# Smaller fetches of the feed-forward constants, and six transformer layers written out

## The diff under test

The seven columns of `fvb` become three tiles with a fetch and a semaphore each: `fvg` (Gelu biases, fetched in slot 10), `fvl` (gate-product biases, slot 15) and `fvo` (b2, slot 16). The fetch of the next layer's four weight groups goes from slot 16 to slot 17. In every slot SyncE does its `reload` ahead of its `spread` instead of after it. Layers 1 to 5 are a Python loop, so the hardware loop is gone, all layer numbers are constants, and `running` says what the type of the layer number said before.

```diff
@@ -531,7 +531,7 @@
         w1 = sb("lt_w1", [P, 2 * DI])
         w1h, w1l = sb("lt_w1h", [P, 2 * DI], FP32R), sb("lt_w1l", [P, 2 * DI], FP32R)
         w2 = sb("lt_w2", [P, 3 * P])
-        fva, fvb = sb("lt_fva", [P, 2]), sb("lt_fvb", [P, 7])
+        fva, fvo, fvl, fvg = [sb("lt_fv" + n, [P, k]) for n, k in (("a", 2), ("o", 2), ("l", 3), ("g", 3))]
         tab = sb("lt_tab", [P, DEPTH * 8 * DH])
 
         xc = sb("lt_xc", [P, T])
@@ -556,8 +556,8 @@
         rot, mask = res["rot"], res["mask"]
 
         whigh, wlow, w1high, w1low = [sem("lt_" + n) for n in ("whigh", "wlow", "w1high", "w1low")]
-        w1ld, w2ld, fvald, fvbld, qsld, tabd, ipad, ist = [sem("lt_" + n) for n in (
-            "w1ld", "w2ld", "fvald", "fvbld", "qsld", "tabd", "ipad", "ist")]
+        w1ld, w2ld, fvald, fvold, fvlld, fvgld, qsld, tabd, ipad, ist = [sem("lt_" + n) for n in (
+            "w1ld", "w2ld", "fvald", "fvold", "fvlld", "fvgld", "qsld", "tabd", "ipad", "ist")]
         wrld, wold = [[sem(f"lt_{n}{j}") for j in range(GJ)] for n in ("wrld", "wold")]
         qkp, sqd, rotd, padd, ssd, qkd, tT, tE = [[sem(f"lt_{n}{t}") for t in range(2)] for n in (
             "qkp", "sqd", "rotd", "padd", "ssd", "qkd", "tT", "tE")]
@@ -586,6 +586,10 @@
             src = d[name][bass.ds(layer, 1), :, o:o + n]
             sp.dma_start(dst[:, :], src.rearrange("a p n -> (a p) n")).then_inc(s, 16)
 
+        def running(layer):
+
+            return not isinstance(layer, int) or 0 < layer < DEPTH
+
         def high_group(act, layer, j):
 
             act.wait_ge(wrld[j], layer * 16 + 16)
@@ -600,7 +604,7 @@
         def high_up(act, layer):
 
             act.wait_ge(w1ld, layer * 16 + 16)
-            if not isinstance(layer, int):
+            if running(layer):
                 act.wait_ge(fa, layer * (3 * NP))
             nc.scalar.activation(w1h[:, :], w1[:, :], ACT.Copy).then_inc(w1high, 1)
 
@@ -624,7 +628,9 @@
                     load_output_group(sp, 0, j)
                 load_columns(sp, w2, "lt_w2", 0, 0, w2ld)
                 load_columns(sp, fva, "lt_fv", 0, 0, fvald)
-                load_columns(sp, fvb, "lt_fv", 0, 2, fvbld)
+                load_columns(sp, fvo, "lt_fv", 0, 2, fvold)
+                load_columns(sp, fvl, "lt_fv", 0, 3, fvlld)
+                load_columns(sp, fvg, "lt_fv", 0, 6, fvgld)
                 sp.wait_ge(ist, 16)
 
             @block.scalar
@@ -708,7 +714,7 @@
 
             for s in range(UL):
                 slot(0, s)
-            with eng.Fori(1, DEPTH) as layer:
+            for layer in range(1, DEPTH):
                 for s in range(UL):
                     slot(layer, s)
             for s in range(tail):
@@ -738,8 +744,8 @@
                         sp.dma_start(vw[64 * r:64 * r + 64, k, :, :], windows).then_inc(vld[k], 16)
 
                 def reload(layer, s):
-                    later = not (isinstance(layer, int) and layer == 0)
-                    if s == 16:
+                    later = running(layer)
+                    if s == 17:
                         for j in range(GJ):
                             sp.wait_ge(wlow, layer * GJ + (j + 1))
                             load_group(sp, layer + 1, j)
@@ -752,18 +758,24 @@
                     if later and s == 8:
                         sp.wait_ge(fn2, layer * NP)
                         load_columns(sp, fva, "lt_fv", layer, 0, fvald)
+                    if later and s == 10:
+                        sp.wait_ge(fgd, layer * (3 * NP))
+                        load_columns(sp, fvg, "lt_fv", layer, 6, fvgld)
+                    if later and s == 15:
+                        sp.wait_ge(fhd, layer * (3 * NP))
+                        load_columns(sp, fvl, "lt_fv", layer, 3, fvlld)
                     if later and s == 16:
                         sp.wait_ge(fx, layer * (4 * NP))
-                        load_columns(sp, fvb, "lt_fv", layer, 2, fvbld)
+                        load_columns(sp, fvo, "lt_fv", layer, 2, fvold)
                         sp.wait_ge(fy, layer * NP)
                         load_columns(sp, w2, "lt_w2", layer, 0, w2ld)
 
                 def slot(L, s):
                     u1 = unit(L, s - 1)
+                    if not isinstance(L, int) or L < DEPTH:
+                        reload(L, s)
                     if u1:
                         spread(u1)
-                    if not isinstance(L, int) or L < DEPTH:
-                        reload(L, s)
                 stream(sp, slot, 1)
                 for j in range(GJ):
                     sp.wait_ge(wrld[j], 16 * (DEPTH + 1))
@@ -1019,12 +1031,12 @@
 
                 def gelus(c):
                     if c[1] == 0:
-                        act.wait_ge(fvbld, c[0] * 16 + 16)
+                        act.wait_ge(fvgld, c[0] * 16 + 16)
                     for k, (o, n) in enumerate(DB):
                         upto_pair(act, fg, c, (1, 2, 3)[k], 3)
                         upto_pair(act, fhd, pair(c[0], c[1] - 1), k + 1, 3)
                         into = PT_ if k == 1 else F_
-                        nc.scalar.activation(gl[0:n, k, :], into[0:n, :], ACT.Gelu, bias=fvb[0:n, 4 + k:5 + k]).then_inc(fgd, 1)
+                        nc.scalar.activation(gl[0:n, k, :], into[0:n, :], ACT.Gelu, bias=fvg[0:n, k:k + 1]).then_inc(fgd, 1)
                     nc.scalar.preload_act_table_set("natural_log_exp_and_others")
 
                 def slot(L, s):
@@ -1035,7 +1047,7 @@
                     c = chunk(L, s, 17)
                     if c:
                         gelus(c)
-                    if s == 15 and not isinstance(L, int):
+                    if s == 15 and running(L):
                         high_up(act, L)
                     if u0:
                         square_of(u0, 0)
@@ -1158,19 +1170,23 @@
 
                 def product(c, k):
                     o, n = DB[k]
+                    if c[1] == 0 and k == 0:
+                        dve.wait_ge(fvlld, c[0] * 16 + 16)
                     upto_pair(dve, fa, c, k + 1, 3)
                     upto_pair(dve, fgd, c, k + 1, 3)
                     upto_pair(dve, fy, pair(c[0], c[1] - 1))
-                    nc.vector.scalar_tensor_tensor(out=hh[0:n, k, :], in0=F_[0:n, :], scalar=fvb[0:n, 1 + k:2 + k],
+                    nc.vector.scalar_tensor_tensor(out=hh[0:n, k, :], in0=F_[0:n, :], scalar=fvl[0:n, k:k + 1],
                                                    in1=gl[0:n, k, :], op0=ALU.add, op1=ALU.mult).then_inc(fhd, 1)
 
                 def update(c):
+                    if c[1] == 0:
+                        dve.wait_ge(fvold, c[0] * 16 + 16)
                     upto_pair(dve, fy, c)
                     for i in range(2):
                         for lo, sh in ((0, 0), (64, 1)):
                             b = 2 * c[1] + i
                             x = X[lo:lo + 64, b * XS + sh:b * XS + sh + T]
-                            nc.vector.scalar_tensor_tensor(out=x, in0=F_[lo:lo + 64, i * T:(i + 1) * T], scalar=fvb[lo:lo + 64, 0:1],
+                            nc.vector.scalar_tensor_tensor(out=x, in0=F_[lo:lo + 64, i * T:(i + 1) * T], scalar=fvo[lo:lo + 64, 0:1],
                                                            in1=x, op0=ALU.add, op1=ALU.add).then_inc(fx, 1)
 
                 def slot(L, s):
@@ -1214,7 +1230,7 @@
                     c = chunk(L, s, 23)
                     if c:
                         update(c)
-                dve.wait_ge(fvbld, 16)
+                dve.wait_ge(fvlld, 16)
                 stream(dve, slot, 16)
 
             @block.gpsimd
```

## The computation

```python
def attn_layer(x, Wqkv, qs, ksc, Wo):
    q, k, v = jnp.split(x @ Wqkv, 3, -1)          # 16 heads of 64
    q = l2norm(q) * qs
    k = l2norm(k) * ksc
    ...                                           # rotary tables on q and k
    out = local_attention(q, k, v)                # windows of 32, one look back
    return out @ Wo

def ffn_layer(x, g, bln, W1, b1, W2, b2):
    mu = x.mean(-1, keepdims=True)
    var = ((x - mu) ** 2).mean(-1, keepdims=True)
    xn = (x - mu) / jnp.sqrt(var + 1e-05) * g + bln
    hg = xn @ W1 + b1
    a, gate = jnp.split(hg, 2, -1)
    return a * jax.nn.gelu(gate, approximate=False) @ W2 + b2

for i in range(DEPTH):                            # DEPTH = 6
    x = attn_layer(shift_tokens(x), Wqkv[i], q_scale[i], k_scale[i], Wo[i]) + x
    x = ffn_layer(shift_tokens(x), ln_g[i], ln_b[i], W1[i], b1[i], W2[i], b2[i]) + x
```

## Where the time went without the edit

| | before |
|---|---|
| median of the runs | 4600.66 us |
| profiled execution, its own time | 4586.64 us |
| its span in the profile | 4584.8 us |
| mean granted TensorE clock | 0.927 |
| PE busy | 3930.7 us (86%) |
| VectorE (DVE) busy | 3447.9 us (75%) |
| ScalarE (ACT) busy | 3181.8 us (69%) |
| GpSimd (POOL) busy | 2675.5 us (58%) |
| instruction fetches (two queues) | 10.98 MB |
| instructions in the trace | 169015 |

### One profiled run, no edit

The page is one execution under the profiler, slowest core; times in us unless marked ns, Lnnn a source line. Parts: engine busy times, 40 slices in busy tenths (PEclk is TensorE's granted clock), DMA queues, the critical chain, the costliest instruction groups (busy, mean ns, idle before and its releaser), DMA issues. The chain is left out here.

```text
span 4584.8 us, 169015 instructions
## 1 busy us (share of the span) xinstructions
PE 3930.7 (86%) x64144; PEld 2859.6 (62%) x64144; DVE 3447.9 (75%) x6675; ACT 3181.8 (69%) x10347; POOL 2675.5 (58%) x2513
## 2 busy tenths in 40 slices
PE   7957969998989989899864896999898998989986
PEld 3423437776766767677643664777676776767764
DVE  1131149998989989899843665999898998989984
ACT  3433438887878878788741433888787887878874
POOL 0100137776767767677620333777676776767762
PEclk8978979999999999999985987999999999999997
DMA  1101114343333433334310001434343343333431
GB/s 56 61 8 53 58 47 120 99 107 101 103 103 93 107 103 101 101 94 110 101 38 4 1 0 41 120 104 105 98 106 102 97 107 103 100 105 93 107 105 40
DMA packets 545918, 378.55 MB, mean 83 GB/s; under 512 B 29120, under 2 KB 529600, under 8 KB 542784
## 3 DMA queue, kind: packets, MB, share of 16 engines
q1 hardware_dynamic: 545104, 367.56, 29.1%
HBM read 265.37 MB, written 102.11 MB: 80 GB/s over the span
## 5 line engine op out<-in xcount | busy, mean ns | idle before, releaser
L1250 POOL TENSOR_TENSOR lt_t<-lt_t 128x512 f32<-128x512 f32 x768 | 972.1, 1287 | 734.1 <-DVE lt_t L1088 734.1
L990 ACT ACTIVATE lt_pb<-lt_pb,lt_mx 128x64 f32<-128x64 f32 x3072 | 1023.4, 344 | 0.0
L1256 POOL TENSOR_TENSOR lt_t<-lt_t,lt_rn 128x512 f32<-128x512 f32 x768 | 811.1, 1077 | 121.5 <-DVE lt_rn L1116 121.0
L49 PE MATMUL ps<-lt_wh,lt_xh 128*128 128x512 f32 (+1 forms) x1536 | 590.7, 385 | 153.8 <-DVE lt_t L1088 63.0
L972 ACT ACTIVATE lt_qkT<-ps 128x512 f32<-128x512 f32 x768 | 458.8, 597 | 215.1 <-PE ps L792 215.1
L990 ACT ACTIVATION_READ_ACCUMULATOR lt_pb<-lt_pb,lt_mx 128x1 f32 x3072 | 606.3, 197 | 0.0
L1099 DVE TENSOR_REDUCE lt_ss<-lt_sq 128x8 f32<-128x512 f32 x768 | 520.5, 678 | 19.8 <-ACT lt_sq L967 16.2
L51 PE MATMUL ps<-lt_wh,lt_xl 128*128 128x512 f32 (+1 forms) x1536 | 528.3, 344 | 7.1 <-issue 7.1
L1094 DVE TENSOR_TENSOR lt_t<-ps,lt_tab 128x512 f32<-128x512 f32 x768 | 522.3, 680 | 5.9 <-PE ps L792 4.7
L50 PE MATMUL ps<-lt_wl,lt_xh 128*128 128x512 f32 (+1 forms) x1536 | 526.6, 343 | 0.0
L1088 DVE TENSOR_TENSOR lt_t<-ps,lt_tab 128x512 f32<-128x512 f32 x768 | 523.5, 682 | 2.9
(11 more groups left out here) (196 smaller groups left out, 7993.0 us busy)
## 6 DMA issues: line engine op xcount, KB each, us to landing
lt_vw<-v_scratch SPq DMA_DIRECT2D x768, 256.0 KB, 4.1
v_scratch<-lt_vv SPq DMA_DIRECT2D x384, 256.0 KB, 2.1
lt_wraw<-in_lt_wqkv SPq DMA_DIRECT2D x56, 384.0 KB, 5.1
moe_cbc<-comb_scratch SPq DMA_DIRECT2D x16, 1024.0 KB, 6.9
moe_w<-in_moe_w SPq DMA_DIRECT2D x32, 256.0 KB, 2.8
lt_wo<-in_lt_wo SPq DMA_DIRECT2D x48, 128.0 KB, 4.0
lt_w<-in_lt_w SPq DMA_DIRECT2D x12, 341.0 KB, 4.2
lt_w<-in_lt_w SPq DMA_DIRECT2D x12, 192.0 KB, 5.1
```

What stands on the lines that cost most here:

```text
L49: nc.tensor.matmul(out, lh, rh, start=start, stop=False)
L990: ins = nc.scalar.activation(p, p, ACT.Exp, bias=mx[:, par, c:c + 1], accum_out=sm[:, par, c:c + 1])
L1250: nc.gpsimd.tensor_tensor(o, o, t2[:, t, :], ALU.add).then_inc(padd[t], 1)
L1256: nc.gpsimd.tensor_tensor(o, o, rn[:, u[1] % 2, 8 * t:8 * t + 8].unsqueeze(2).to_broadcast([P, 8, DH]), ALU.mult).then_inc(qkd[t], 1)
```

## A guess before measuring

No single engine was taken to bind (PE and DVE each busy 97 us of 100 mid-layer); the change reaches holes between. 4600.66 - 137 - (33 to 67) = 4397 to 4431 us; predicted 4418, 4368 to 4470 in 8 of 10 cases.

## Measured

New time over old: 0.9599, so faster.

The kernel takes 4420.48 us (median of four runs, 4401.28 to 4423.75) against 4605.91 us before. The ratio is 0.9599, with a 95% interval of 0.9556 to 0.9642. One run of before that took 19783.13 us is left out of the ratio; the median of the other three is 4600.66 us. The profiled execution took 4419.39 us, with a span of 4417.6 us.

What follows compares the result with a forecast made beforehand.

Steps and rivals of the forecast that it cites:

- The constants' wait: ScalarE's 10 waits ahead of the first Gelu of each looped layer, both phases: they go, minus 137 us.
- The remedy: Fetching the Gelu's biases seven slots earlier and the gate's two removes ScalarE's waits, with nothing replacing them: minus 137 us.
- the delayed windows: Weight groups moved ahead of a value store may delay that unit's windows a few us, with three slots of slack.
- The loop's boundary: Back edge of the layer loop: written-out layers need no jump, saving 33 to 67 us over both phases.
- The upper end: Layer boundary: PE busy 108.5 us of 120 against 117 at the dense rate; maybe 8 us each, 67 in all.
- Straight code: Layers written out should cost nothing by themselves, as written-out layer 0 keeps the dense pace, 190.0 us of 200.
- the rival: Looped layers written out: instruction waits of some 4 us every second slot, up to 640 us, near 5070; slower given 0.04.

## Review

### Why the prediction was right, and where it was not

The main cause of the gain is the late issue of one small transfer. ScalarE, which works in order, waited 136.8 us in ten waits for the feed-forward constants of layers 1 to 5 in both phases. The fetch was issued 8.2 us after ScalarE wanted it, because SyncE first waited for a unit's values, for the store of them, and then issued four weight groups. PE stood still behind ScalarE. With the hardware loop put back and only the fetches and SyncE's order changed, the kernel took 4460.64 us instead of 4597.48: 136.8 us, about three quarters of the whole gain of 180 us (4600.66 less 4420.48).

**The constants' wait was forecast at 137 us.** Measured: 136.8 us in the time of the whole kernel, 133.4 us within the phases. That the two agree to a tenth is luck: two other ways of taking the waits away gained 139.8 and 145.3 us. That the wait counted in full was argued from two rows of before, and the runs bear it out: PE's longest wait for a Gelu was 13.6 us where ScalarE's own was 13.8, so there was next to no slack between the two engines.

**The remedy was named too narrowly; this step failed.** The prediction put the gain down to the biases being fetched seven slots earlier (they go out in slot 10 instead of 16, which is six slots earlier and seven ahead of their first use), and saw in the new order on SyncE only a risk of a few us for the unit's windows. The order is a full remedy by itself: with the constants left in one fetch in slot 16, and only the reloads put ahead of the store and the weight groups one slot later, the kernel took 4457.65 us. With the early fetches and the old order it took 4455.90. Either one is enough, and the two do not add up. Nor did the delayed windows cost anything that shows: no engine waits for the window loads in the traces before and after. The rows behind the prediction showed the wait and its length; what the fetch stood behind was in SyncE's timeline, which they did not hold.

**The loop's boundary was forecast at 33 to 67 us.** With the loop put back the changed kernel was 40.2 us slower (4460.64 against 4420.48). Writing out the layers alone gained 45.7 us, 32.6 us without the 13.1 us by which the waits for the constants were shorter there. So the measured size lies in the lower part of the range. The upper end, 8 us a boundary, took the dense rate of PE for a boundary without a jump, 117 us busy of 120. That was wrong: in the kernel after PE is busy 113.2 and 112.4 us of the 120 around the ends of layers 1 and 2, against 108.5 before, since the work at the boundary keeps a hole of its own. PE's timeline at the end of layer 1, with the loop put back:

```profile
1168.22 0.71 PE L49 MATMUL ps<-lt_wh,lt_xh 128*128 128x512 f32 x1 [3.73 <-issue]
1168.72 0.63 PE L50 MATMUL ps<-lt_wl,lt_xh 128*128 128x512 f32 x1
1171.44 0.59 PE L51 MATMUL ps<-lt_wh,lt_xl 128*128 128x512 f32 x1 [2.09 <-issue]
```

And in the kernel after, where no jump is left:

```profile
1174.34 0.66 PE L49 MATMUL ps<-lt_wh,lt_xh 128*128 128x512 f32 x1 [2.07 <-DVE lt_t L1100]
1174.80 0.63 PE L50 MATMUL ps<-lt_wl,lt_xh 128*128 128x512 f32 x1
1175.23 0.63 PE L51 MATMUL ps<-lt_wh,lt_xl 128*128 128x512 f32 x1
```

Two waits at the jump, 3.73 and 2.09 us, become one of 2.07 us for VectorE, and the next matmuls here still start 0.43 us apart. A wait of 2.05 to 2.07 us for VectorE stands at each of the first five layer ends of phase 1 in the kernel after; this is what is left.

**Straight code was said to cost nothing by itself.** No cost of it shows: PE's "issue" waits ahead of the L49 matmuls are gone, PE is busy 96.9 us of 100 in the middle of a layer (1200 to 1300 us) as it was busy 97.4 before, and the rival, code that waits for its instructions every second slot, did not come. (PE's weight loads at L49 have more waits named "issue" than before, 165.6 us against 87.4, but they have lost those for VectorE, 87.0 us; their idle time there fell from 288.9 to 267.5 us.) The trace of before already told the two apart. Entering the loop for the first time, in sequence, PE shows no "issue" wait around the boundary from layer 0 to layer 1:

```profile
909.77 0.50 PE L49 MATMUL ps<-lt_rh,lt_w1h 128*128 128x512 f32 x1 [0.77 <-POOL lt_rl L1268]
...
914.06 0.50 PE L49 MATMUL ps<-lt_wh,lt_xh 128*128 128x512 f32 x1 [1.92 <-DVE lt_t L1088]
```

Only the jumps back waited, about 4 us each and, in phase 1 of the kernel before, 1.4 to 2.0 us more two matmuls later. By the Trainium skill, "Runtime: NRT & Kernel Launch", section "Instruction fetch mechanics", instructions are fetched ahead in sequence only, and a taken branch to a place that is not held has to fetch it first. These traces agree: 8 waits of about 4 us with the jumps, and none in the kernel after, which has no jump. Instruction fetches point the same way, with 10.98 MB over the whole program before, 11.01 with the loop put back and 10.24 after; that PE's waits are such fetches is not shown directly.

**The time itself was 4418 us forecast, 4420.48 measured.** The closeness is partly luck. In the profiled run the phases lost 174.1 us, the start 3.4, and the stretch between the phases gave back 10.2 us, which no step of the prediction held. That stretch alone differs by 18 us from profile to profile, seven times the miss of 2.5 us.

### What to carry to other kernels

A transfer's cost to the consumer begins where it stands in its issuer's program: a small fetch behind a store that waits for data is late by all that stands ahead of it. Before splitting or moving a fetch, read the issuer's timeline at the time of the wait, and put what is ready to go ahead of what waits. The Trainium skill, "Perfetto Trace Analysis", section "DMA Optimizations", says that splitting transfers may let some start sooner; here it did (layer 1's Gelu biases went out at 990.82 us, the seven columns together at 1054.09 before), but the order alone did as much (4418.87 us without the split, 4420.48 with it). Writing out a loop is worth what its jumps cost, here about 40 us for eight of them; the wait is read as the idle time at the first instruction behind the jump, and only that part goes which the work at the boundary does not need anyway.

### What the runs showed of the hardware

A short hole in PE's work can be followed by a stretch at half clock. Behind the 15.6 us in which PE was all but idle, 3.7 us ran at a granted clock of 0.50; behind the 4.3 us of a jump back of the loop, 4.4 us did. In the kernel after, the ten holes of 2.05 to 2.08 us at the first five layer ends of both phases go either way. Behind the one that ends at 1174.34 us, and behind four others, matmuls start 0.43 us apart, at once or about 1 us later, where the same shape at full clock starts 0.23 us apart; behind the one that ends at 1438.35 us, and behind four others, they do not. Here is that one, and then the stretch around either (window, length, PE's busy time and matmuls, granted clock, DMA share, GB/s).

```profile
1438.35 0.47 PE L49 MATMUL ps<-lt_wh,lt_xh 128*128 128x512 f32 x1 [2.06 <-DVE lt_t L1100]
1438.66 0.39 PE L50 MATMUL ps<-lt_wl,lt_xh 128*128 128x512 f32 x1
1438.89 0.40 PE L51 MATMUL ps<-lt_wh,lt_xl 128*128 128x512 f32 x1
```

```profile
1170.00:1190.00 20.00, 17.13 (x261) 0.91 0.19 57
1434.00:1454.00 20.00, 16.97 (x320) 1.00 0.28 79
```

The slow stretch does not show in the time. The layer that begins with one at 1174.34 us takes 264.01 us, the next one, without, 264.21, and the one after that, with one again, 263.96; VectorE is busy for 255 to 256 us of each. Nor did the ten holes cost much more than their length: taking away 136.8 us of waits gained 136.8, 139.8 and 145.3 us in three runs. The granted clock of a layer rose from 0.96 to 0.99 with the holes gone, and to 1.00 in the layer without a slow stretch.

The stretch between the two phases, whose computation is the same in all seven kernels, took between 640.3 us (SyncE's order alone changed) and 658.0 us (layers written out, and nothing else). Here are these two, with the busy times of PE, PEld, DVE, ACT and POOL, the granted clock, the DMA share and GB/s.

```profile
2305.50:2945.80 640.30, 476.61 (x4958) 365.40 (x4959) 415.82 (x752) 302.48 (x803) 259.31 (x251) 0.84 0.13 37
2352.70:3010.70 658.00, 496.98 (x4957) 379.51 (x4958) 417.06 (x752) 302.11 (x803) 259.57 (x251) 0.81 0.13 36
```

It goes with the granted clock: 0.84 at 640.3 us, 0.83 at 644.5 and 647.3, 0.82 at 651.2 and 651.9, 0.81 at 654.7 and 658.0. Between the two shown PE's busy time grows by 20.4 us and VectorE's by 1.2. What sets the clock there is not shown. The three written-out kernels are among the four longest, but one profile of each does not tell whether writing out has a part in it. The spread of 18 us is on a par with what the smaller terms are worth, and a reason to compare phases and not spans.
